# Expert answers added onto the output block by block by a scatter that adds, instead of stored, gathered and summed at the end

## The diff under test

Each row sent to `scratch` is 260 floats wide now: 256 of data, the token's weight for that expert (`WEIGHT`), the token's number (`PLACE`), and two unused. As the two copies of a row carry different weights, ScalarE makes a twin of each row. The weights are computed in each turn of stage b and not once at the end. `xall` is stored to the output in each turn of stage b. In the block loop `answer(j)` scales by the weight column, and GpSimd scatters the scaled rows onto the output in DRAM with an addition, each scatter waiting for the landing of the one before. Empty slots carry weight 0 and one of 128 token numbers of a spare sequence, the output having 17 sequences of which 16 are returned. The store back, the gathers, the sums and the final stores are gone.

```diff
+RW, WEIGHT, PLACE = DM + 4, DM, DM + 1
-        scratch = nc.dram_tensor("scratch", (SLOTS, DM), F32, kind="Internal").ap()
+        scratch = nc.dram_tensor("scratch", (SLOTS, RW), F32, kind="Internal").ap()
...
         def scalar_b(act, f):
+            def gate_exp(it):
+                gap = gate_w[:, 0, 4 * it:4 * it + 4]
+                act.wait_ge(sig("gate_gap"), it + 1)
+                f(gap, gap, ACT.Exp).then_inc(sig("gate_exp"), 1)
...
                 for u in range(4):
                     out_of_psum(u, "b_tr", xT_b, "b_xT")
+                if it > 0:
+                    gate_exp(it - 1)
                 w_high(0)
...
                     out_of_psum(u, "b_tr5", xT_b, "b_xT5")
+                for u in range(4):
+                    f(parcel[1][u][:, 0:DM], sent[u], ACT.Copy).then_inc(sig("b_twin"), 1)
...
             def answer(j):
                 act.wait_ge(sig("c_y"), j + 1)
                 if j >= 3:
-                    act.wait_ge(sig(f"row_out{j % 3}"), 16 * (j // 3))
-                f(row_out[j % 3], ps_y(), ACT.Copy).then_inc(sig("c_yo"), 1)
+                    act.wait_ge(sig("landed"), 16 * (j - 2))
+                f(row_out[j % 3], ps_y(), ACT.Copy, scale=row_in[j % 6][:, WEIGHT:WEIGHT + 1]).then_inc(sig("c_yo"), 1)
...
         def vector_b(dve, own):
...
+                tt(gate_w[:, 0, 4 * it:4 * it + 4], best2, best, ALU.subtract).then_inc(sig("gate_gap"), 1)
+
+            def weights_of(it):
+                dve.wait_ge(sig("gate_exp"), it + 1)
+                e, total = [gate_w[:, n, 4 * it:4 * it + 4] for n in (0, 2)]
+                first = sent_w[0][:, :, WEIGHT]
+                link(ts(total, e, 1.0, None, ALU.add))
+                link(dve.reciprocal(first, total))
+                mark(tt(sent_w[1][:, :, WEIGHT], first[:, 0:2], e[:, 0:2], ALU.mult))
+                for u in (2, 3):
+                    mark(tt(parcel[1][u][:, WEIGHT:WEIGHT + 1], first[:, u:u + 1], e[:, u:u + 1], ALU.mult))
 
             def slots_of(it):
+                weights_of(it)
                 dve.wait_ge(sig("b_ranks"), it + 1)
...
+                def places():
+                    t = token[:, 4 * it:4 * it + 4]
+                    mark(cp(sent_w[0][:, :, PLACE].bitcast(I32), t))
+                    mark(cp(sent_w[1][:, :, PLACE].bitcast(I32), t[:, 0:2]))
+                    for u in (2, 3):
+                        mark(cp(parcel[1][u][:, PLACE:PLACE + 1].bitcast(I32), t[:, u:u + 1]))
...
                 each(b4n)
+                places()
                 each(b6)
...
         def pool_b(pool):
...
+                pool.wait_ge(sig("b_twin"), 4 * it + 4)
...
-                        pool.indirect_dma_start(scratch, bass.IndirectOffsetOnAxis(ap=place, axis=0), sent[u], None)\
+                        pool.indirect_dma_start(scratch, bass.IndirectOffsetOnAxis(ap=place, axis=0), parcel[k][u], None)\
...
-            for n in range(3):
-                pool.wait_ge(sig(f"row_out{n}"), 16 * (NB // 3))
-            for b in range(NSEQ):
-                for k in range(2):
-                    pool.indirect_dma_start(back[b][k], None, scratch,
-                                            bass.IndirectOffsetOnAxis(ap=slots[:, k, b:b + 1], axis=0))\
-                        .then_inc(sig(f"back{b // 4}"), 16)
+            pool.wait_ge(sig("stored"), 16 * (BTURNS + 1))
+            for j in range(NB):
+                pool.wait_ge(sig("c_yo"), j + 1)
+                if j >= 1:
+                    pool.wait_ge(sig("landed"), 16 * j)
+                place = row_in[j % 6][:, PLACE:PLACE + 1].bitcast(I32)
+                pool.indirect_dma_start(out_rows, bass.IndirectOffsetOnAxis(ap=place, axis=0), row_out[j % 3], None,
+                                        compute_op=ALU.add).then_inc(sig("landed"), 16)
 
         def sync_b(sp):
...
                     load(p, 2 * it + p)
+                for u in range(4):
+                    sp.wait_ge(sig("b_var5", u), at("b_var5", it, u))
+                sp.dma_start(outs[:, 4 * it:4 * it + 4, :], xall[:, 4 * it:4 * it + 4, :]).then_inc(sig("stored"), 16)
...
             def rows_in(j):
                 if j >= 6:
-                    sp.wait_ge(sig("c_xT"), j - 5)
+                    sp.wait_ge(sig("landed"), 16 * (j - 5))
...
-            def rows_out(j):
-                sp.wait_ge(sig("c_yo"), j + 1)
-                sp.dma_start(scratch[bass.ds(place[j], P), :], row_out[j % 3]).then_inc(sig(f"row_out{j % 3}"), 16)
```

More of the change, by code:

```diff
@@ L174, in program @@
         acc = sb("acc", [P, 2, T])
-        mixT = sb("mixT", [P, 2, T])
+        blank, token = sb("blank", [P, RW]), sb("token", [P, NSEQ], I32)
+        mixT = blank[:, 0:DM].rearrange("p (h t) -> p h t", h=2)
         xall = sb("xall", [P, NSEQ, DM])
@@ L248, in program @@
         A = a
-        n_consts = 16 + 2 + 9 + 3
+        n_consts = 18 + 2 + 9 + 3
         def ps_f(u, b, w=512, o=0):
@@ L312, in program @@
         PER = {"act": 0, "pool": 14, "pool_b": 12, "dve": 170, "dve_b": 44, "dve_c": 26}
-        sent = [x[:].rearrange("p k t -> p (k t)") for x in cT] + [x[:, 1792:2048] for x in ptf]
+        rows_f = rows[:].rearrange("p i d -> p (i d)")
+        sent_w = [rows_f[:, 0:4 * RW].rearrange("p (u c) -> p u c", c=RW),
+                  rows_f[:, 4 * RW:6 * RW].rearrange("p (u c) -> p u c", c=RW)]
+        parcel = [[rows_f[:, u * RW:(u + 1) * RW] for u in range(4)],
+                [rows_f[:, u * RW:(u + 1) * RW] for u in (4, 5)] + [x[:, 1560:1560 + RW] for x in ptf]]
+        sent = [x[:, 0:DM] for x in parcel[0]]
         stage_gu = [b[:] for b in big]
@@ L328, in program @@
         bst_b, mv_b, rstd_b = four(bst, 1536, 6), four(mv, 1544, 2), four(rstd, 1552, 6)
-        row_in = [ptf[0][:, n * DM:(n + 1) * DM] for n in range(6)]
+        row_in = [ptf[0][:, n * RW:(n + 1) * RW] for n in range(6)]
         row_out = [ptf[1][:, n * DM:(n + 1) * DM] for n in range(3)]
-        xTh = [ptf[0][:, 1536 + n * P:1536 + (n + 1) * P].bitcast(H16) for n in range(2)]
-        xTl = [ptf[0][:, 1792 + n * P:1792 + (n + 1) * P].bitcast(H16) for n in range(2)]
+        xTh = [ptf[0][:, 1560 + n * P:1560 + (n + 1) * P].bitcast(H16) for n in range(2)]
+        xTl = [xin[0][:, n * P:(n + 1) * P].bitcast(H16) for n in range(2)]
         v32 = vall[:].rearrange("p b h e -> p (b h e)")
@@ L338, in program @@
         hTl = [v32[:, 2560 + n * 256:2560 + (n + 1) * 256].bitcast(H16) for n in range(2)]
-        e32 = experts[:].rearrange("p e n -> p (e n)")
-        back = [[e32[:, (2 * b + k) * 512:(2 * b + k + 1) * 512].bitcast(F32) for k in range(2)] for b in range(NSEQ)]
+        out_rows = out.rearrange("b t d -> (b t) d")
         def ps_b(u, bank, w=512, o=0):
@@ L501, in scalar_b @@
                     out_of_psum(u, "b_tr5", xT_b, "b_xT5")
-            act.wait_ge(sig("gate_gap"), 1)
-            f(gate_w[:, 0], gate_w[:, 0], ACT.Exp).then_inc(sig("gate_exp"), 1)
+                for u in range(4):
+                    f(parcel[1][u][:, 0:DM], sent[u], ACT.Copy).then_inc(sig("b_twin"), 1)
+            gate_exp(BTURNS - 1)
             def rows_high(j):
@@ L544, in vector_b @@
             own.link(tt(accf, accf, decay[:].rearrange("p h t -> p (h t)"), ALU.mult))
-            mixf = mixT[:].rearrange("p h t -> p (h t)")
+            mixf = mixT.rearrange("p h t -> p (h t)")
             dve.wait_ge(sig("cleared"), CLEARED)
@@ L685, in vector_b @@
             cp(blocks[:], block_f[:]).then_inc(sig("blocks"), 1)
[L686 to L690, removed]
             def rows_low(j):
@@ L717, in vector_b @@
                     hidden_low(n - 1)
-            for g in range(4):
-                dve.wait_ge(sig(f"back{g}"), 128)
-                for k in range(2):
[L722 to L728, removed]
         def pool_b(pool):
@@ L771, in load @@
                 sp.dma_start(stage_dn[p], A["dn"][e]).then_inc(sig(f"w{p}_in"), 16)
+            outs = out.rearrange("b t d -> t b d")
             sp.wait_ge(sig("mixT"), 1)
@@ L786, in rows_in @@
                 if j >= 6:
-                    sp.wait_ge(sig("c_xT"), j - 5)
+                    sp.wait_ge(sig("landed"), 16 * (j - 5))
                 place[j] = sp.value_load(blocks[0:1, 0, j:j + 1], min_val=0, max_val=SLOTS - P)
                 sp.dma_start(row_in[j % 6], scratch[bass.ds(place[j], P), :]).then_inc(sig(f"row_in{j % 6}"), 16)
-            def rows_out(j):
-                sp.wait_ge(sig("c_yo"), j + 1)
-                sp.dma_start(scratch[bass.ds(place[j], P), :], row_out[j % 3]).then_inc(sig(f"row_out{j % 3}"), 16)
-            for j in range(6):
+            for j in range(NB):
                 rows_in(j)
[L797 to L805, removed]
+            sp.wait_ge(sig("stored"), 16 * (BTURNS + 1))
+            sp.wait_ge(sig("landed"), 16 * NB)
         block = ctx.enter_context(nc.Block())
@@ L827, in _ @@
                       (ebias, "ebias"), (wm, "wm"), (wh, "wh"), (wgo, "wgo"), (gw, "gw"),
```

(17 more changed lines are left out.)

## The computation

```python
x = hidden_states.reshape(-1, h)                      # 2048 tokens x 256
probs = softmax(x @ gate_weight.T)                    # 8 experts
top_v, top_i = top_k(probs, 2)
top_v = top_v / top_v.sum(-1, keepdims=True)
combine_w = einsum('tke,tk->te', one_hot(top_i), top_v)
def expert_step(acc, inp):                            # scan over the experts
    gu, dp, w = inp                                   # (1024,256), (256,512)
    gate, up = split(x @ gu.T, 2, axis=-1)
    y = (silu(gate) * up) @ dp.T
    return acc + w[:, None] * y, None
out = x_residual + acc                                # x here is LayerNorm(x_residual)
```

## Baseline

| | us |
|---|---|
| median of 3 runs | 2018.16 (2017.08 to 2021.89) |
| the profiled execution, its time / its span | 2016.88 / 2015.1 |
| PE / DVE / ACT / POOL busy over the span | 1388.9 / 1346.3 / 640.3 / 207.5 |
| 1650 to 1700 us (stage b): PE / DVE / ACT / POOL busy of 50, granted clock | 29.23 / 35.76 / 13.17 / 27.32, 0.70 |
| 1850 to 1900 us (the blocks): the same | 50.00 / 18.81 / 19.08 / 0.00, 1.00 |
| 1975 to 2015 us (behind the blocks): the same, of 40 | 0.00 / 13.38 / 0.00 / 24.25, 0.50 |

### Profiler output for the unedited kernel

The page is one execution under the profiler, slowest core; times in us unless marked ns, Lnnn a source line. Parts: engine busy times, 40 slices in busy tenths (PEclk is TensorE's granted clock), DMA queues, the critical chain, the costliest instruction groups (busy, mean ns, idle before and its releaser), DMA issues.

```text
span 2015.1 us, 37567 instructions
## 1 busy us (share of the span) xinstructions
PE 1388.9 (69%) x14598; PEld 1065.2 (53%) x14598; DVE 1346.3 (67%) x2684; ACT 640.3 (32%) x1482; POOL 207.5 (10%) x401
## 2 busy tenths in 40 slices
PE   1775777568757876786678677867775555569990
PEld 1664565456545655564556455645664444436660
DVE  3877786768676867786677777777867566633332
ACT  2233423332342234323523252334223422223330
POOL 0010001000100000000000000100010036410006
PEclk9786778678767865786688568857785576679995
DMA  9800000000000000000000000000000023111114
GB/s 349 269 1 1 1 13 1 1 2 12 1 1 13 1 1 1 13 2 0 1 13 1 1 1 13 1 1 1 2 1 0 34 95 133 52 61 58 59 50 126
DMA packets 47742, 70.10 MB, mean 35 GB/s; under 512 B 4737, under 2 KB 42049, under 8 KB 46017
## 3 DMA queue, kind: packets, MB, share of 16 engines
q1 hardware_dynamic: 44480, 59.08, 8.7%
q0 software_dynamic: 3072, 8.39, 1.2%
HBM read 36.40 MB, written 31.06 MB: 33 GB/s over the span
## 4 chain that ended last, share of the span: by engine, by line
issue 66%; PE 16%; DVE 9%; POOL 6%; ACT 2%; SPq 1%; DMA 0%; POOLq 0%; DVEq 0%; ACTq 0%
PE ps L859 11%; POOL rstd L1270 2%; PE ps L863 2%; POOL experts L763 1%; SPq L814 1%; POOL rstd L1269 1%; DVE experts L635 1%; PE ps L451 1%; PE ps L961 1%; ACT big L1194 1%; PE ps L378 1%; PE ps L424 0%; DVE ptf L1436 0%; DVE st L1510 0%; ACT experts L491 0%
## 5 line engine op out<-in xcount | busy, mean ns | idle before, releaser
L1194 ACT ACTIVATE big<-ps,st 128x128 f32<-128x128 f32 x768 | 206.1, 405 | 176.7 <-DVE st L1512 176.7
L961 PE MATMUL ps<-ident,big 128*128 128x128 f32 x1024 | 193.9, 355 | 83.6 <-ACT big L1194 63.3
L961 PEld LDWEIGHTS ps<-ident,big 128*128 128x128 f32 x1024 | 161.7, 186 | 107.2 <-ACT big L1194 77.7
L1200 ACT ACTIVATE ptf<-ps 128x1024 f16<-128x1024 f32 x128 | 131.9, 1041 | 105.4 <-PE ps L961 104.2
L1436 DVE TENSOR_TENSOR ptf<-ps,ptf 128x1024 f16<-128x1024 f32 x128 | 152.6, 1219 | 17.5 <-ACT ptf L1200 17.4
L1510 DVE TENSOR_REDUCE st<-ps 128x8 f32<-128x1024 f32 x96 | 117.0, 1219 | 69.8 <-PE ps L859 69.8
L1269 POOL TENSOR_TENSOR rstd<-mv,eps 128x1 f32<-128x1 f32 x80 | 15.2, 189 | 1409.5 <-DVE mv L1327 1409.5
L859 PE MATMUL ps<-wo,qhl 128*128 128x256 f32 x512 | 145.6, 451 | 0.0
L859 PEld LDWEIGHTS ps<-wo,qhl 128*128 128x128 f32 x512 | 116.1, 232 | 22.6 <-issue 0.6
L863 PE MATMUL ps<-k_h,qhl 32*128 32x64 f16 x2048 | 82.3, 227 | 48.8 <-issue 33.8
L859 PE MATMUL ps<-experts,ptf 128*128 x468 | 109.7, 385 | 0.0
(11 more groups left out here) (316 smaller groups left out, 3445.8 us busy)
## 6 DMA issues: line engine op xcount, KB each, us to landing
scratch<-mixT SPq DMA_DIRECT2D x10, 1920.0 KB, 16.7
big<-in_gu SPq DMA_DIRECT2D x8, 1024.0 KB, 5.0
ptf<-scratch SPq DMA_DIRECT2D x39, 128.0 KB, 2.0
scratch<-ptf SPq DMA_DIRECT2D x39, 128.0 KB, 1.7
kf<-in_dn SPq DMA_DIRECT2D x8, 512.0 KB, 5.9
xin<-in_x SPq DMA_DIRECT2D x16, 128.0 KB, 2.2
cin<-in_ctx SPq DMA_DIRECT2D x16, 128.0 KB, 3.4
big<-in_wq SPq DMA_DIRECT2D x2, 1024.0 KB, 6.4
```

The lines of the kernel that those rows point to most:

```text
L961: m = pe.transpose(ps_f(u, j // 4, P, (j % 4) * P), big[u][:, j * P:(j + 1) * P], ident[:])
L1194: m = f(big[u][:, c], ps_all[u][:, c], ACT.Exp, scale=scale, bias=st32[u][:, 3, j:j + 1])
L1200: f(pt_h[u][:, c], ps_all[u][:, c], ACT.Copy).then_inc(sig(f"pt{n}h{h}", u), 1)
```

## Timing with the edit

Faster: a run takes 1.6% less time than it did.

The changed kernel takes 1985.44 us (1984.31 to 1988.33) against 2017.63 us before. The ratio is 0.9838, with a 95% interval of 0.9824 to 0.9852: 32 us faster, where 40 were forecast (1978 against 2018.2). The profiled execution took 1985.27 us, its span is 1983.1 us, the mean granted clock 0.752 against 0.751.

A forecast was written before the change was run, and what follows sets the result against it. The prediction took GpSimd's queue of gathers to bound the kernel behind the block loop; 2018.2 us minus 47 saved there plus 7 of added work gave 1978 us, with a range from 1967 to 2000.

The forecast's parts named there:

- the condition on which the loop kept its pace: Block loop: each scatter waits for the previous landing, 4.2 us a block, just under the blocks' 4.4 us.
- the section behind the last answer: After the block loop: 51.6 us bound by GpSimd's gathers, all removed but one scatter with its landing, 47 us saved.
- the row at 2008.4 us: End of the kernel before: read as the start of the last scale-and-add, in a span of 2015.1 us.
- one scatter, 4 us to land and 0.5 to the end: Behind the last answer: one adding scatter lands in 4 us, then 0.5 us to the end, leaving 4.5 us.
- The cost of the addition itself: Scatter landing: a plain one takes 2.7 us; with the read of the destination, an estimated 4 us.
- The wait for the landing: Block loop: each scatter waits for the landing of the one before, 4 us plus 0.2 us for the semaphore.
- The added work, 7 us on the path: Middle stage: about eleven small VectorE operations a turn, some 2.3 us, plus output stores and later weight loads; 7 us in all.
- the output stores and the later loads of expert weights: Sync queue, middle stage: output store ahead of the next expert weights, whose loads start later; counted within the 7 us.
- The weight in the answer: Block loop, answer(j): scaling by the weight is free, a scale of a copy that runs anyway.
- The block loop keeps its pace: Block loop: stays bound by TensorE, blocks following each other in 4.4 us.
- The road to a slower kernel: Block loop: scatters needing 5.8 us to land and release add 55 us, ending about 2033 us; chance of slower 0.10.

## Afterwards

### Why the prediction was right, and where its sum was off

The time was forecast at 1978 us, within 1967 to 2000, and came out at 1985.4, ratio 0.9838 (0.9824 to 0.9852). The direction and its reason held; one term of the sum was well off, and the condition on which the loop kept its pace held with far less to spare than was thought.

**The main cause: the section behind the last answer.** Before, 51.6 us lay between the end of the last answer (the copy that takes the last block's result out of PSUM) and the end of the span: 32 gathers on GpSimd, one per 1.26 us, then the last additions and stores. With the change 12.7 us lie there. With gathers and additions left out of the kernel before, and its output stored ahead of the blocks, it took 1969.86 us, ratio 0.9755 (0.9738 to 0.9773). So taking that section away is worth some 50 us, and the change gains 32 of them. The prediction said just this: the gathers bind the end, and all of it goes but one scatter. (It read the row at 2008.4 us as the last scale-and-add; that row holds the last eight. Its sum goes by the end of the span and is not touched.)

**The term that was mis-sized: one scatter, 4 us to land and 0.5 to the end.** That put 4.5 us behind the last answer; it was 12.7, so 38.9 us were saved and not 47. Two things make the 8.2 us.

- The queue, 5.0 us. The prediction spread the answers evenly at 4.4 us, found a chain of 4.2 us just short enough, and stopped there. The last three answers are only 2.2 us apart, as no new blocks' work lies between them (the trace of the kernel before already had its last ones at 1961.01 and 1963.15), while a scatter can follow the one before only after 4.5 us: 3.8 to land and 0.75 to get going again. So the last scatter went out 5.0 us after the last answer. With every second block added onto another array, so that a scatter waits for the one two before it, the last one left 0.4 us after its answer. With plain scatters in place of adding ones, 3.2 us apart, it left 2.1 us after.
- GpSimd's own end, 3.1 us more than was allowed for: 7.6 us lie behind the start of the last scatter, and not 4.5. Its closing drain, which the program's end waits for, ends 5.9 us after its last scatter instruction, 3.4 us after the sync engine has seen the last landing. With plain scatters the landing came sooner and the drain still ended 5.9 us after the instruction; without any scatter onto the output the wait at the closing barrier was 0.2 us instead of 3.6. The prediction had no such term. Why the drain takes that long stays open.

**The cost of the addition itself.** It was estimated at 1.3 us on top of a landing of 2.7. Measured in the same place, a plain scatter of 128 KB lands 2.4 us after its issue and an adding one 3.8 us, and the adding one occupies GpSimd for 1.55 us instead of 0.96. So the estimate of 4 us to land was near. The Trainium skill, DMA: Bandwidth & Descriptors, Anatomy of one DMA, fits such a DMA as 2.0 us plus its bytes at 436 GB/s, an estimate of 2.3 us for 131072 bytes; the plain scatter agrees with its 2.4, the adding one does not.

**The wait for the landing.** Each scatter's wait for the one before was taken as given, and it set the queue. The Trainium skill, DMA: Bandwidth & Descriptors, Rules for kernel authors, says why it stands there: an accumulating DMA reads its destination and writes it later, another write landing in between is lost, and one is to wait for the earlier DMA's semaphore. No run here left the wait out on the same array, as two blocks can hold the same token.

**The added work, 7 us on the path.** By the profiles the span has gained 6.9 us up to the last answer, but that the two numbers meet is partly luck. The stage that routes the tokens and sends their rows (stage b) gained 4.3 us (159.4 against 155.1). With the weights, places and twins taken out it was back at 155.05 us with the output stores and the later loads of expert weights still in it, so those two, which the prediction counted in, cost nothing. The median of that run, 1983.92 us, is too near 1985.44 to show it by itself. Most of the 4.3 us goes by VectorE, busy 3.9 us longer there; that is read from the traces and not shown by a run, as the granted clock fell too, from 0.70 to 0.66. Another 2.2 us came ahead of stage b; as the kernel before, with only its closing section changed, reached stage b 3.5 us later than in its own first trace, these are not shown to be the change's. The rest is 0.4 us. The weight in the answer is not quite free, 0.47 us for a scaled copy against 0.38, but without the scatters the block loop took 168.2 us against 168.1.

**The block loop keeps its pace.** This held, and partly by luck: 169.3 us from first to last answer, against 168.1 before and 168.2 with the scatters left out. The prediction set a chain of 4.2 us (4 to land, 0.2 for the semaphore) against blocks of 4.4. Both were low: the chain took 4.5 us (3.8 and 0.75), and the blocks, apart from the last ones, came 4.55 us apart. Of the 38 scatters behind the first, 33 started 0.75 us after the landing before them, so nearly all waited for the chain and not for their answer. The first ones lagged some 0.9 us behind their answers and the sixteenth 0.4, a gain of under 0.05 us a block; that was the whole margin, where the prediction had counted on 0.2. With a chain 1 us longer, 38 blocks would each have come about 0.95 us later, by estimate 36 us and more than the change gained. The road to a slower kernel, which the prediction named, was real and missed by little.

### What to carry to other kernels

Work that waits behind the last block can be handed to DMA block by block, if the chain of one block's hand-over (issue, landing, release) is shorter than a block; compare it with the loop's steady pace and also with the faster pace at which the last blocks drain, since that sets the queue at the end. The queue of a chain of dependent additions goes away when they alternate between targets that don't overlap: the last scatter then left 0.4 us behind its answer and not 5.0. No run here paid for adding the two targets up, so whether that is a gain is not shown. And count what the issuing engine does after its last DMA: here GpSimd's drain ended 3.4 us after the sync engine had seen the last landing.

### What the runs showed of the hardware

- A scatter of 128 rows of 1024 bytes that adds went out as 144 packets, the plain one as 48 (39 scatters, 7152 against 3408 packets on the software queue with the rest equal), and landed in 3.8 us against 2.4.
- GpSimd's closing drain ended 5.3 us after its last gather in the kernel before (2011.9 against 2006.6), and 5.9 us after its last scatter in both kinds, though the adding one lands 1.4 us later.
- A scatter that waited for the landing of the one before started 0.75 us after it, one that waited for its answer alone 0.28 us after that.
- Additions onto two arrays issued 2.2 us apart ran without waiting for each other, though each takes 3.8 us to land.
- The part ahead of stage b, equal in code in the kernel before with and without its closing section, ended at 1610.3 us in one trace and 1613.8 in the other, so differences of 2 us there can't be read from one profile. The length of stage b up to its last scatters repeated better: 155.1 us in three traces without the added work, 159.1 to 159.4 in four with it.
